# A new order for the lists of all five engines in a fused gated attention and ternary feed-forward kernel

## The chip, the core and the metric

The kernel runs on one core of a Trainium2 chip. The metric is device time in microseconds (us) of one execution, as the median of several. A core has five engines with instruction lists of their own that run in order and meet only at semaphores: TensorE (PE, matrix products into PSUM), VectorE (DVE), ScalarE (ACT), GpSimd (POOL, which does not read PSUM here) and SyncE (SP, which issues nearly all DMAs here).

## The reference

For each of 4 batch rows of 512 tokens of width 512 (cut to what matters; `_layernorm`, `silu` and `softmax` are the usual ones, the masks are data):

```python
def attention(ctx, mask, pad, qc, Wq, bq, Wk, bk):          # ctx 4 x 512 x 128
    q, k = ctx @ Wq.T + bq, ctx @ Wk.T + bk
    scores = (q @ k.T) * 128 ** -0.5 * qc                    # qc = layernorm(x): 512 x 512
    return softmax(where(mask | pad, -inf, scores))          # 512 x 512, added to x

def qlinear(x, w):                                           # eps = 1e-5
    ws = mean(abs(w)) + eps
    wq = clip(round(w / ws), -1, 1)                          # ternary weights
    xs = max(abs(x), axis=-1) / 127 + eps
    return (round(x / xs) @ wq.T) * xs * ws                  # 8-bit activations

def ffn(x):                                                  # 512 -> 2048 -> 512
    return qlinear(silu(qlinear(x, w_gate)) * qlinear(x, w_up), w_down)

x = x + tanh(g_xattn) * attention(ctx, mask, pad, layernorm(x), ...)
x = x + tanh(g_ffn) * ffn(layernorm(x))
```

## The kernel before

**Tiles and products.** The 2048 tokens are 16 tiles of 128, four to a batch row; tile t belongs to batch row t // 4. For each tile TensorE computes `score(t)` (one product in float32, 512 columns) and then, in float16, `gate(t, n)` and `up(t, n)` for four chunks n of 512 hidden columns and `down(t, quarter)` for four quarters of the hidden width. Each of these 192 steps is a group of four products of 128 x 128 by 512 columns. Ahead of them come `project_q(b)` and `project_k(b)`, four each.

**The weights.** Each of the three matrices is loaded in four chunks of 1 MB (`load_w(m, n)`, m = 0 gate, 1 up, 2 down). Absolute sums over all of it (`weight_abs`, mostly on ScalarE; `magnitude` with `magnitude_sum` for one gate chunk) meet in `weight_sum(m)` on TensorE and `weight_scale(m)` on DVE; only then can each chunk be scaled and rounded (`weight_round`) and clipped to ternary (`weight_bound`, all on DVE). The down matrix is staged where the gate matrix was, and x of batch rows 2 and 3 where the up matrix was.

**A tile's way.** Statistics (`stats1`), `score` and `mask_and_max` on DVE; per group of tiles `rstd` and `exp_bias` on GpSimd, `exp` on ScalarE, `valid_sums` on GpSimd and `gate_sums` on DVE; then `residual1` (x plus the gated softmax), `stats2`, `centre`, `absmax_x`, and per pair of tiles `std2`, `inverse_x` and `gate_scales`; then `quantise_x` and a transpose, which TensorE does for tiles 0 to 3 (`transpose_x` with `copy_xT`) and a DMA for the others. `silu` (ScalarE) reads the gate product and `product` (DVE) multiplies it by the up product; `absmax_hidden` in two halves, `inverse_hidden`, `quantise_hidden(t, h)` in two halves, a DMA transpose of each (`transpose_hidden`), the down products, `residual2` and `store`.

**What sets the order.** Each engine's list is written out by hand, step by step, at the end of its function; nothing is reordered at run time. Tables name the engine of a step for each tile: `RESIDUAL_BY`, `CENTRE_BY`, `QUANTISE_BY` and `HQ_BY` (V is DVE, P GpSimd, A ScalarE) and `SIGN_BY` for the rounding of weight chunks (V DVE, Q GpSimd, X ScalarE). PSUM holds two banks for gate products, three for up and two for down, so `gate` of the c-th chunk waits for `silu` of chunk c - 2 (`L1010`), `up` for `product` of chunk c - 3 (`L1026`), and `down` for `residual2` of two tiles earlier (`L1044`). On SP, a DMA that waits for a semaphore holds up everything behind it in the list.

Of the kernel before, what the change touches and what calls it, by code (L numbers as in the profile page):

```python
# [67 lines left out]
def flamingo_block(nc, x, ctxT, masks, params, w_gate, w_up, w_down, out):  # L68
    stack = ExitStack()
    with stack:  # L70
# [199 lines left out]
        HQ_BY = ['PA', 'AP', 'VP', 'PA', 'PV', 'VA', 'AP', 'VA', 'PA', 'VA', 'VP', 'PV', 'PP', 'AA', 'VV', 'AA']  # L270
# [45 lines left out]
        SIGN_BY = ['VQQQ', 'QXQX', 'QXVQ']  # L316
        BOUND_BY = ["VVVV", "VVVV", "VVVV"]
# [48 lines left out]
        def _(sp):  # L366
# [44 lines left out]

            load_ctx(0)
            load_x(0)
            load_x(1)
            load_ctx(1)
            load_masks()
            load_w(0, 2)
            load_w(0, 0)
            load_w(0, 1)
            load_w(0, 3)  # L420
            load_ctx(3)
            load_ctx(2)
            load_w(1, 0)
            load_x(2)
            load_w(1, 1)
            load_w(1, 2)
            load_w(1, 3)
            load_w(2, 2)
            load_x(3)
            load_w(2, 1)  # L430
            load_w(2, 0)
            load_w(2, 3)
            load_x(4)
            transpose_x(4)
            transpose_hidden(0, 0)
            transpose_x(5)
            transpose_hidden(1, 0)
            transpose_hidden(1, 1)
            transpose_x(6)
            transpose_hidden(0, 1)  # L440
            transpose_hidden(2, 0)
            transpose_hidden(2, 1)
            transpose_x(7)
            transpose_hidden(3, 0)
            transpose_hidden(3, 1)
            transpose_hidden(4, 0)
# [50 lines left out]
        def _(pool):  # L497
# [1289 lines left out]
```

## Time and profile before

| what | value |
|---|---|
| runs of the kernel (3) | median 215.94 us, 215.91 to 216.05 |
| profiled execution, first to last instruction (span) | 214.6 us |
| median of the runs less that span | 1.34 us |
| busy: PE, DVE, ACT, POOL | 200.7, 183.7, 115.9, 100.2 us |
| DMA | 32.84 MB, mean 153 GB/s |

The profiled execution has no time of its own beside its span; the runs' median stands for it. The profile lists how long each engine was busy, what ended each of its waits, and the clock that was granted to TensorE (1.00 is 2.4 GHz, 0.50 is 1.2 GHz). Product durations overlap, since products are pipelined: what counts is the distance of their starts.

### The profile page before, as it was taken

The numbers are of one execution on the slowest core, as the hardware profiler recorded it, in microseconds if no ns is written. First come the engines' busy times: TensorE is split into PE (matmuls) and PEld (weight loads), VectorE is DVE, ScalarE is ACT, GpSimd is POOL, SyncE is SP. The second block draws the span as 40 slices with busy tenths as digits, with TensorE's granted clock in tenths as the row PEclk, the third lists the DMA queues.
The fourth block names the chain that finished last, engine by engine and source line by source line (L and its number), as shares of the span: only waits on it lengthen the run. The fifth ranks groups of instructions, "written<-read, shape, count | busy, mean of one in ns | idle before, by whom it ended". The sixth has DMA issues, their size and how long they took to land.

```text
span 214.6 us, 2898 instructions
## 1 busy us (share of the span) xinstructions
PE 200.7 (94%) x862; PEld 90.5 (42%) x862; DVE 183.7 (86%) x378; ACT 115.9 (54%) x161; POOL 100.2 (47%) x152
## 2 busy tenths in 40 slices
PE   8766876999999999999999999999999999999993
PEld 7322322444443444444444444444444444444441
DVE  0898979999999999999999989979999899259921
ACT  2169789899599773396062354945243231334320
POOL 2437798934798955779632004427253019100000
PEclk9999579999999999999999999999999999999999
DMA  6999990189907153065236115308751932293692
GB/s 194 423 418 414 403 414 8 24 310 433 389 22 74 28 97 75 0 125 98 56 66 124 28 21 150 98 0 101 224 95 26 229 64 53 42 234 117 124 221 98
DMA packets 47360, 32.84 MB, mean 153 GB/s; under 512 B 40944, under 2 KB 41072, under 8 KB 45808
## 3 DMA queue, kind: packets, MB, share of 16 engines
q1 hardware_dynamic: 47200, 32.51, 53.1%
q10 hardware_dynamic: 144, 0.13, 0.5%
q8 instruction: 7, 0.11, 0.2%
q14 instruction: 9, 0.07, 0.1%
HBM read 18.48 MB, written 4.19 MB: 106 GB/s over the span
## 4 chain that ended last, share of the span: by engine, by line
PE 71%; DMA 11%; ACT 6%; POOL 5%; SPq 3%; issue 2%; DVE 1%; POOLq 0%
PE pD L1048 26%; PE pG L1012 22%; PE pU L1028 19%; DMA stage_b<-in_L_ffn_w_up 10%; PE pA L980 4%; POOL x L544 2%; ACT up_w L730 2%; ACT probs L753 2%; POOL probs L541 1%; DMA xqT<-xq 1%; SPq L388 1%; ACT up_w L736 1%; SPq L383 1%; ACT hid L786 1%; SPq L375 1%
## 5 line engine op out<-in xcount | busy, mean ns | idle before, releaser
L786 ACT ACTIVATE hid<-pG,act_g 128x512 f32<-128x512 f32 x64 | 42.9, 684 | 49.9 <-PE pG L1012 41.6
L1012 PE MATMUL pG<-gate_w,xqT 128*128 128x512 f16 x256 | 62.3, 379 | 2.1 <-ACT kT L749 1.8
L1028 PE MATMUL pU<-up_w,xqT 128*128 128x512 f16 x256 | 61.4, 379 | 0.0
L1048 PE MATMUL pD<-down_w,stage_b 128*128 128x512 f16 x256 | 60.2, 379 | 0.0
L1379 DVE TENSOR_TENSOR hid<-pU,hid 128x512 f32<-128x512 f32 x64 | 42.3, 682 | 8.4 <-ACT hid L786 6.3
L1012 PEld LDWEIGHTS pG<-gate_w,xqT 128*128 128x128 f16 x256 | 24.7, 98 | 33.6 <-issue 4.5
L1028 PEld LDWEIGHTS pU<-up_w,xqT 128*128 128x128 f16 x256 | 24.9, 98 | 31.7 <-issue 1.7
L1048 PEld LDWEIGHTS pD<-down_w,stage_b 128*128 128x128 f16 x256 | 25.0, 98 | 30.6 <-issue 0.6
L608 POOL TENSOR_SCALAR stage_b<-hid,inv 128x1024 f16<-128x1024 f32 x11 | 14.2, 1295 | 19.7 <-DVE inv L1397 19.7
L1388 DVE TENSOR_REDUCE am<-hid 128x1 f32<-128x1025 f32 x16 | 19.4, 1210 | 0.1
L1384 DVE TENSOR_REDUCE hid<-hid 128x1 f32<-128x1024 f32 x16 | 19.2, 1203 | 0.0
L793 ACT ACTIVATE stage_b<-hid,inv 128x1024 f16<-128x1024 f32 x12 | 13.6, 1143 | 9.2 <-DVE inv L1397 9.2
L753 ACT ACTIVATE probs<-probs,negb,rstd 128x512 f32<-128x512 f32 x16 | 12.8, 804 | 8.5 <-POOL negb L525 8.5
L980 PE MATMUL pA<-kT,qT 128*128 128x512 f32 x26 | 14.4, 636 | 0.8 <-DVE probs L1300 0.8
L601 POOL TENSOR_SCALAR out_scale<-den,act_e,down_k 128x1 f32<-128x1 f32 x16 | 5.8, 372 | 19.5 <-DVE den L1394 19.5
L571 POOL TENSOR_TENSOR xs<-den,resd 128x2 f32<-128x2 f32 x8 | 2.2, 279 | 22.3 <-DVE resd L1352 22.1
L1408 DVE SCALAR_TENSOR_TENSOR stage_b<-pD,out_scale,stage_b 128x512 f32<-128x512 f32 x8 | 6.0, 749 | 6.6 <-PE pD L1048 6.3
L1307 DVE CUSTOM_DVE_ANT_0 probs<-probs,mask_u 128x512 f32<-128x512 f32 x16 | 10.6, 689 | 0.0
L1346 DVE TENSOR_REDUCE am<-probs 128x1 f32<-128x512 f32 x16 | 10.5, 672 | 0.0
L541 POOL TENSOR_SCALAR probs<-probs,rsum,tanh_g 128x512 f32<-128x512 f32 x11 | 8.5, 770 | 3.1 <-DVE rsum L1313 3.1
L563 POOL TENSOR_SCALAR xq<-probs,inv 128x512 f16<-128x512 f32 x8 | 7.2, 902 | 3.6 <-DVE inv L1363 3.4
L544 POOL TENSOR_TENSOR x<-probs,x 128x512 f32<-128x512 f32 x6 | 8.2, 1373 | 0.5
(106 smaller groups left out, 243.6 us busy)
## 6 DMA issues: line engine op xcount, KB each, us to landing
stage_a<-in_L_ffn_w_gate SPq DMA_DIRECT2D x4, 1024.0 KB, 11.4
stage_b<-in_L_ffn_w_up SPq DMA_DIRECT2D x4, 1024.0 KB, 17.4
stage_a<-in_L_ffn_w_down SPq DMA_DIRECT2D x4, 1024.0 KB, 11.5
stage_b<-in_x SPq DMA_DIRECT2D x2, 1024.0 KB, 12.0
out<-x SPq DMA_DIRECT2D x8, 256.0 KB, 2.4
out<-stage_b SPq DMA_DIRECT2D x8, 256.0 KB, 2.2
ctx_s<-in_ctx SPq DMA_DIRECT2D x4, 256.0 KB, 10.2
x<-in_x SPq DMA_DIRECT2D x2, 512.0 KB, 5.2
```

What stands on the lines that cost most here:

```text
L544: pool.tensor_tensor(xt(t), probs_t, xt(t), ALU.add).then_inc(x2_pool, 1)
L608: pool.tensor_scalar(out16, part, inv2[:, t:t + 1], 1.0, ALU.mult, ALU.mult).then_inc(hq_pool, 1)
L753: act.activation(probs[:, t % NP, :], probs[:, t % NP, :], ACT.Exp, scale=rstd1[:, t:t + 1], bias=negb[:, t:t + 1], accum_out=sums[:, t:t ...
L786: act.activation(hid[:, t % NH, n * 512:(n + 1) * 512], pG[c % NG][:, :], ACT.Silu, scale=act_g[:, t:t + 1]).then_inc(silu_done, 1)
L793: act.activation(out16, part, ACT.Identity, scale=inv2[:, t:t + 1]).then_inc(hq_act, 1)
L980: pe.matmul(bank[:, :], qT[:, b % NQ, j * P:(j + 1) * P], kT[:, b % NQ, :], start=True, stop=True)\
L1012: ins = pe.matmul(pG[c % NG][:, :], xqT[:, t // TILES % 2, t % TILES, k, :], gate_w[:, n, k, :], start=k == 0, stop=k == KD - 1)
L1028: ins = pe.matmul(pU[c % NU][:, :], xqT[:, t // TILES % 2, t % TILES, k, :], up_w[:, n, k, :], start=k == 0, stop=k == KD - 1)
L1048: ins = pe.matmul(pD[t % ND][:, :], hidT[:, t % 2, k, :], down_w[:, k // KD, k % KD, :], start=k == 0, stop=k == KI - 1)
L1379: dve.tensor_tensor(part, pU[c % NU][:, :], part, ALU.mult).then_inc(prod_done, 1)
L1384: dve.tensor_reduce(hid[:, t % NH, I:I + 1], hid[:, t % NH, 0:1024], AX.X, ALU.max, apply_absolute_value=True).then_inc(am2_part, 1)
L1388: dve.tensor_reduce(am2[:, t:t + 1], hid[:, t % NH, 1024:I + 1], AX.X, ALU.max, apply_absolute_value=True).then_inc(am2_done, 1)
```

## The change

The lists of SP, GpSimd, ScalarE, TensorE and DVE are permuted, and some steps go to another engine by the tables. The products, the buffers and the arithmetic stay. `up_scales` gets a wait of its own for the scales it reads. The diff is 1248 lines long; shown are the tables, the added wait and, of each list, the parts up to the first pairs of tiles, with what is moved behind them told in words.

```diff
-        RESIDUAL_BY = 'VPPVPPPPPVPPPVVP'
-        CENTRE_BY = 'VPAAVAPAAPVAAVPA'
-        QUANTISE_BY = 'VPPPPPPPAPVAVVAV'
+        RESIDUAL_BY = 'VPPPPPPPPPPPPVPP'
+        CENTRE_BY = 'PPAAVAPAAAPVVVPV'
+        QUANTISE_BY = 'VPPPPPPPAVVPPVAV'
-        HQ_BY = ['PA', 'AP', 'VP', 'PA', 'PV', 'VA', 'AP', 'VA', 'PA', 'VA', 'VP', 'PV', 'PP', 'AA', 'VV', 'AA']
+        HQ_BY = ['PA', 'AP', 'PP', 'PP', 'AP', 'AP', 'PA', 'AV', 'AA', 'AP', 'PA', 'VV', 'VV', 'AV', 'AV', 'VV']
-        SIGN_BY = ['VQQQ', 'QXQX', 'QXVQ']
+        SIGN_BY = ['VQQQ', 'QXQX', 'QQQX']
             def up_scales(p):
                 t0, t1 = pair(p)
+                pool.wait_ge(xs_done, p + 1)
```

The SP list, before and after, up to the second DMA transpose:

```python
# before
load_ctx(0); load_x(0); load_x(1); load_ctx(1); load_masks(); load_w(0, 2); load_w(0, 0); load_w(0, 1); load_w(0, 3)
load_ctx(3); load_ctx(2); load_w(1, 0); load_x(2); load_w(1, 1); load_w(1, 2); load_w(1, 3)
load_w(2, 2); load_x(3); load_w(2, 1); load_w(2, 0); load_w(2, 3); load_x(4)
transpose_x(4); transpose_hidden(0, 0); transpose_x(5)
# after
load_w(0, 0); load_x(0); load_ctx(0); load_ctx(1); load_x(1); load_masks(); load_w(0, 2); load_w(0, 1); load_w(0, 3)
load_ctx(2); load_w(1, 0); load_x(2); load_ctx(3); load_w(1, 1); load_w(1, 2); load_w(1, 3)
load_w(2, 1); load_w(2, 0); load_w(2, 2); load_w(2, 3)
transpose_x(4); load_x(4); load_x(3); transpose_x(5)
```

Behind that SP issues stores earlier: `store(0)` ahead of `transpose_x(8)`, `store(2)` and `store(3)` ahead of `transpose_x(10)` (before: `store(0)` behind `transpose_x(11)`).

The ScalarE list up to the second group of exps:

```python
# before
tanh_gains(); k_copy(0); k_copy(1); exp(0); exp(1); weight_abs(0, 0); weight_abs(0, 1); weight_abs(0, 2); q_copy(1)
exp(2); exp(3); q_copy(2); weight_abs(1, 0); weight_abs(1, 1); k_copy(2); centre(2); centre(3); weight_abs(1, 2)
k_copy(3); weight_abs(1, 4); q_copy(3); silu(0, 0); silu(1, 0); weight_round(1, 1); silu(0, 1); silu(1, 1)
silu(0, 2); silu(1, 2); weight_round(1, 3); silu(0, 3); exp(4); exp(5); exp(6); exp(7); silu(1, 3); silu(2, 0); silu(3, 0)
# after
k_copy(0); weight_abs(0, 0); k_copy(1); q_copy(1); tanh_gains(); exp(0); exp(1); weight_abs(0, 1); weight_abs(0, 2)
exp(2); exp(3); silu_table(); q_copy(2); k_copy(2); weight_abs(1, 0); q_copy(3); k_copy(3); weight_abs(1, 1); silu(0, 0)
weight_abs(1, 2); silu(1, 0); weight_abs(1, 4); silu(0, 1); centre(2); silu(1, 1); silu(0, 2); centre(3); silu(1, 2)
weight_round(1, 1); silu(0, 3); weight_abs(2, 0); silu(1, 3); weight_round(1, 3); silu(2, 0); silu(3, 0)
exp(4); exp(5); exp(6); exp(7)
```

The GpSimd list from the first residual to the rounding of tile 4:

```python
# before
residual1(1); rstd(1); centre(1); exp_bias(1); std2(0); valid_sums(1); quantise_x(1); residual1(2); weight_round(0, 1)
weight_round(0, 2); std2(1); gate_scales(0); weight_round(0, 3); quantise_x(2); quantise_x(3); weight_round(1, 0)
rstd(2); exp_bias(2); weight_round(1, 2); valid_sums(2); gate_scales(1); up_scales(0); up_scales(1)
residual1(4); residual1(5); std2(2); residual1(6); residual1(7); quantise_x(4)
# after (rstd(1) now ahead of exp_bias(0))
residual1(1); exp_bias(1); centre(0); centre(1); std2(0); valid_sums(1); residual1(2); weight_round(0, 1); quantise_x(1)
gate_scales(0); residual1(3); weight_round(0, 2); weight_round(0, 3); std2(1); weight_round(1, 0); mask(2)
quantise_x(2); quantise_x(3); weight_round(1, 2); rstd(2); gate_scales(1); exp_bias(2); up_scales(0); valid_sums(2)
residual1(4); residual1(5); std2(2); quantise_x(4)
```

Behind it GpSimd's list has `weight_round(2, 0)`, `std2(3)`, `weight_round(2, 1)`, `quantise_x(6)`, `weight_round(2, 2)` where it had `std2(3)`, `weight_round(2, 0)`, `quantise_x(6)`, `quantise_x(7)`, `weight_round(2, 3)`.

The TensorE list from the first transpose to the first `up` groups:

```python
# before
transpose_x(0); transpose_x(1); score(4); score(5); project_k(3); project_q(3); gate(0, 0); score(6); weight_sum(1)
gate(1, 0); transpose_x(2); gate(0, 1); gate(1, 1); score(7); transpose_x(3); gate(0, 2); gate(1, 2); up(0, 0); up(1, 0)
# after
score(4); project_q(3); transpose_x(0); project_k(3); transpose_x(1); gate(0, 0); score(5); gate(1, 0); gate(0, 1)
score(6); gate(1, 1); weight_sum(1); gate(0, 2); gate(1, 2); gate(0, 3); gate(1, 3); up(0, 0); up(1, 0); transpose_x(2); score(7)
```

Further on, `up(8, 0)` follows `down(4, 0)`, `down(3, 3)`, where `gate(8, 0)` followed `down(4, 3)`; the last ten groups ahead of `down(15, 0)` are down products, where it was twelve. DVE's list is permuted to match: `weight_round(0, 0)` behind `inverse_x(0)`, `weight_bound(0, 0)` ahead of `score(4)`, `magnitude(3)` ahead of `score(2)`, and later steps accordingly.

## Rows read from the trace of the kernel before

**Rows 1.** Part 1 of the page: busy time, share of the span, instructions.

```profile
PE 200.7 (94%) x862; PEld 90.5 (42%) x862; DVE 183.7 (86%) x378; ACT 115.9 (54%) x161; POOL 100.2 (47%) x152
```

**Rows 2.** Busy time by stage: stretch, length, each engine, clock, DMA share, GB/s.

```profile
4.76:34.73 29.97, 20.74 (x47) 7.73 (x48) 25.90 (x60) 20.09 (x29) 19.97 (x28) 0.89 0.94 380
34.73:66.86 32.13, 31.70 (x144) 13.91 (x145) 31.38 (x69) 29.05 (x38) 23.26 (x32) 1.00 0.54 201
66.86:211.33 144.47, 144.46 (x656) 65.32 (x656) 125.55 (x249) 65.28 (x94) 55.75 (x83) 1.00 0.46 96
```

**Rows 3.** The chain that ended last, its final TensorE piece: start, length.

```profile
197.50 13.83 PE pD L1048 x64
```

**Rows 4.** TensorE in order of time: start, length, line, what, idle before.

```profile
4.76 1.25 PE L962 MATMUL pA<-ctx_s,params_s 128*128 128x512 f32 x2
...
15.50 3.71 PE L934 MATMUL pD<-hid,ones 128*128 128x512 f32 x8 [2.06 <-DVE hid L1424]
21.29 0.38 PE L947 MATMUL pD<-abs_part,ones 128*128 128x3 f32 x2 [2.08 <-ACT gate_w L730]
...
26.61 2.02 PE L980 MATMUL pA<-kT,qT 128*128 128x512 f32 x2
...
43.11 1.89 PE L1028 MATMUL pU<-up_w,xqT 128*128 128x512 f16 x8
```

**Rows 5.** Busy time by stretch of the head, columns as in rows 2.

```profile
0.00:4.00 4.00, 3.02 (x14) 3.03 (x15) 0.00 (x0) 1.28 (x1) 1.19 (x10) 1.00 0.50 122
4.00:6.00 2.00, 2.00 (x7) 1.25 (x7) 0.16 (x2) 0.20 (x1) 0.00 (x0) 1.00 1.06 409
6.00:22.00 16.00, 10.71 (x26) 4.19 (x25) 14.77 (x32) 9.64 (x14) 8.96 (x16) 1.00 1.03 418
22.00:24.00 2.00, 2.00 (x4) 0.57 (x2) 1.93 (x6) 1.41 (x4) 1.40 (x3) 0.54 0.99 374
...
28.00:30.00 2.00, 1.16 (x2) 0.30 (x2) 1.33 (x3) 1.73 (x1) 2.00 (x2) 0.76 1.04 434
```

**Rows 6.** Part 6 of the page: DMA issues, size each, median us to landing.

```profile
stage_a<-in_L_ffn_w_gate SPq DMA_DIRECT2D x4, 1024.0 KB, 11.4
...
ctx_s<-in_ctx SPq DMA_DIRECT2D x4, 256.0 KB, 10.2
x<-in_x SPq DMA_DIRECT2D x2, 512.0 KB, 5.2
...
xqT<-xq SPq DMA_TRANSPOSE x12, 2.6
```

**Rows 7.** DVE in order of time: the first statistics and first scores.

```profile
6.00 0.69 DVE L1290 BATCH_NORM_STATS2 st<-x 128x6 f32<-128x512 f32 x1 [1.38 <-DMA x<-in_x]
...
10.05 1.60 DVE L1300 SCALAR_TENSOR_TENSOR probs<-x,mv,pU 128x512 f32<-128x512 f32 x2
```

**Rows 8.** ScalarE in order of time: third gate sum, table load, exp(7).

```profile
19.23 1.91 ACT L730 ACTIVATE gate_w<-stage_a 128x2048 f16<-128x2048 f32 x1 [0.44 <-DMA stage_a<-in_L_ffn_w_gate]
...
46.61 1.28 ACT L753 ACT_TABLE_LOAD   x1
...
50.31 0.80 ACT L753 ACTIVATE probs<-probs,negb,rstd 128x512 f32<-128x512 f32 x1
```

**Rows 9.** GpSimd: groups by line (busy, mean ns, idle before), and one in time.

```profile
L541 POOL TENSOR_SCALAR probs<-probs,rsum,tanh_g 128x512 f32<-128x512 f32 x11 | 8.5, 770 | 3.1 <-DVE rsum L1313 3.1
L544 POOL TENSOR_TENSOR x<-probs,x 128x512 f32<-128x512 f32 x6 | 8.2, 1373 | 0.5
L594 POOL TENSOR_SCALAR gate_w<-stage_a,winv 128x2048 f16<-128x2048 f32 x3 | 5.9, 1967 | 0.0
...
26.99 1.58 POOL L544 TENSOR_TENSOR x<-probs,x 128x512 f32<-128x512 f32 x1
...
38.57 1.98 POOL L594 TENSOR_SCALAR up_w<-stage_b,winv 128x2048 f16<-128x2048 f32 x1
```

**Rows 10.** SP in order of time: load_x(3), and the first DMA transpose.

```profile
42.31 0.38 SPq L375 DMA_DIRECT2D stage_b<-in_x  x1
...
64.27 1.29 SPq L396 DMA_TRANSPOSE xqT<-xq  x1
```

More of the change, by code:

```diff
@@ L697, in _ @@
-            scale_out(6)
+            residual1(14)
+            std2(6)
+            up_scales(5)
             scale_out(7)
-            std2(6)
-            residual1(15)
+            quantise_x(12)
             gate_scales(6)
-            up_scales(5)
             up_scales(6)
@@ L1500, in _ @@
+            score(4)
+            stats2(2)
+            copy_xT(1)
+            weight_bound(0, 1)
+            stats1(6)
+            score(5)
+            stats2(3)
+            weight_abs(1, 3)
+            weight_bound(0, 2)
+            weight_scale(1)
+            weight_bound(0, 3)
+            stats1(7)
             absmax_x(2)
             absmax_x(3)
-            weight_abs(1, 3)
+            weight_bound(1, 0)
             inverse_x(1)
-            stats1(6)
-            weight_scale(1)
+            mask_and_max(4)
@@ L1563, in _ @@
-            product(4, 2)
-            absmax_x(6)
-            mask_and_max(8)
-            absmax_x(7)
-            score(9)
-            inverse_x(3)
-            weight_bound(2, 0)
-            product(4, 3)
-            weight_round(2, 2)
-            weight_bound(2, 1)
+            product(4, 0)
+            stats2(6)
+            weight_scale(2)
+            stats2(7)
+            stats1(8)
+            absmax_x(6)
+            product(4, 1)
+            score(8)
+            absmax_x(7)
@@ L1581, in _ @@
+            reciprocal_scale(2)
+            score(9)
+            stats1(10)
+            inverse_hidden(2)
+            mask_and_max(9)
+            score(10)
+            inverse_std2(3)
             stats1(11)
[L1582 removed]
             product(5, 0)
             mask_and_max(10)
[L1585 to L1591 removed]
@@ L1615, in _ @@
-            inverse_hidden(5)
-            stats2(10)
-            stats2(11)
-            stats1(12)
-            centre(10)
-            product(7, 0)
-            quantise_hidden(5, 0)
-            score(12)
             inverse_std2(4)
             product(7, 1)
+            residual2(2)
+            stats1(12)
             product(7, 2)
-            absmax_x(10)
-            absmax_x(11)
-            residual2(3)
-            inverse_x(5)
+            score(12)
+            stats2(10)
+            quantise_x(9)
@@ L1642, in _ @@
             inverse_hidden(6)
-            score(14)
+            residual2(3)
+            product(8, 2)
+            inverse_x(5)
+            quantise_x(10)
+            residual2(4)
+            product(8, 3)
+            inverse_std2(5)
+            absmax_hidden(7, 0)
+            stats1(14)
             stats1(15)
             mask_and_max(13)
-            mask_and_max(14)
-            inverse_std2(5)
-            product(8, 2)
-            product(8, 3)
-            absmax_hidden(7, 0)
```

687 lines of the change are left out of this document (338 added, 349 removed).

## Prediction, on record before the change was run

> **What bounds the kernel now.** I read the page first [rows 1]: TensorE is busy 94% of the span, far ahead of the next engine. The second view is the busy time by stage [rows 2]. It cuts the span where TensorE's work changes: up to 4.76 us warm-up products, up to 34.73 projections, scores and waits, up to 66.86 the gate and up products of tiles 0 to 3, then everything from `gate(4, 0)` on. After 34.73 the engine idles 0.43 us of 32.13, then 0.01 us of 144.47. Every edit of order behind that point therefore moves work in an already full queue: the count of products is the same before and after, so no order can shorten these stages, and it can only open gaps. A group of four products takes 0.864 us (13.83/16, [rows 3]), a score 0.86.
>
> The third view is TensorE's own line of time [rows 4]. What can be won lies ahead of 34.73: of 29.97 us the engine worked 20.74, at a mean granted clock of 0.89 [rows 2]. It waited 2.06 us for a DVE magnitude and 2.08 us for a ScalarE absolute sum. The fourth view is the clock and the bytes by stretch [rows 5]: the clock was 1.00 up to 22 us, 0.54 and lower behind the second of those gaps, and came back in 28 to 30 us. At half rate, which is 1.2 GHz, the score pair at 26.61 took 2.02 us [rows 4], twice what such a pair takes at full rate.
>
> So the new time is the start of `gate(4, 0)`, a point at which both orders have done the same products, plus 144.47 us, plus new gaps behind it, plus the last 3.27 us [rows 2]. Before: 66.86 + 144.47 + 3.27 = 214.6 us, the span. The runs' median, 215.94, lies 1.34 us above that span, and I add the same 1.34.
>
> **Later first loads.** The SP list now issues `load_w(0, 0)` and `load_x(0)` ahead of `load_ctx(0)`. That is 1024 + 512 + 256 KB = 1.84 MB [rows 6] instead of 0.26 MB. Bytes moved by 6.0 us: 0.49 + 0.82 = 1.31 MB [rows 5]; the other 0.53 MB at 418 GB/s end at 7.3 us. How much later the reader sees them: before, ctx 0 and x 0 (0.79 MB) were through at 4.7 by the same rows, and the statistics of x 0 began at 6.00 [rows 7], 1.3 later. So `project_q(0)` starts at 8.6 instead of 4.76 [rows 4], and TensorE idles 3.9 us in one piece behind its warm-up.
>
> Does the clock fall in that gap? The rows show it full behind one gap of 2.06 us and fallen behind a second of 2.08 [rows 4, 5]; this one is nearly as long as both. I take it that it falls and that the two projections run at half rate, 2 x 1.72 us, to 12.0; that it is back for the scores, because ahead of the rise before 30 us TensorE had also just worked through (26.61, [rows 4]). Bounds: no fall, which saves 1.7 us of this head, and a half rate that also takes `score(0)` and `score(1)`, which costs 1.7 more. The Trainium skill (TensorE: Matmul & The Clock Gate, section "Part 1: The HAM clock gate") says that the throttled state is the default and that activity releases it. By that rule the sum below stays, and the 215.3 us of a clock that holds drop out; the fall behind 22 us [rows 5] agrees with it.
>
> From there I follow the lists, by durations of the rows. `k_copy(0)` ends at 12.7 and the first score reaches DVE at 13.8, where it did at 10.05 [rows 7]: 3.75 us late. ScalarE then passes `k_copy(1)`, `q_copy(1)`, tanh and two exps, to 18.8, and `weight_abs(0, 1)` and `(0, 2)` at 1.9 each, to 22.6. It had ended them at 21.2 [rows 8], so 2.4 us of the delay are made up, as `weight_abs(0, 0)` now runs while the scores are awaited. `weight_scale(0)` is later still: `gate_sums(0)` at 20.2, `residual1(1)` on GpSimd 2.4 [rows 9], then two statistics, `centre(0)` (now GpSimd's) and an absmax lie ahead of it, so 24.3, where it had followed the sum that TensorE ended at 21.67 [rows 4]. Moving `centre(0)` costs nothing by itself, since `stats2(1)` runs beside it. `gate_sums(1)` comes at 26.4.
>
> **GpSimd's long stretch.** From 26.4 its list runs through `residual1(2)` 2.4, `weight_round(0, 1)` 1.95, `quantise_x(1)` 0.95, `gate_scales(0)` 0.8, `residual1(3)` 2.4 (moved here from DVE, where it is one instruction), `weight_round(0, 2)` and `(0, 3)` 3.9, `std2(1)` 1.15 and `weight_round(1, 0)` 1.95: 15.5, ending at 42.0. The three large kinds have rows [rows 9]; the residual pair is taken at 2.4, not at its mean of 2.14, as its adds took up to 1.58 in the head. Before, the last of these ended at 40.55 [rows 9]. DVE bounds that chunk in 0.65, so `up(0, 0)` starts at 42.75. It had started at 43.11 [rows 4]; so TensorE is 0.36 ahead, and as it has by then done two gate groups more, and one score and two transposes (0.34 each) fewer, 0.19 more: about 0.55 ahead. That is all that the early start of the gates (`q_copy(3)` and `k_copy(3)` no longer behind `weight_abs(1, 2)`; first gate at about 32.4 instead of 34.73) leaves. The early `silu_table()` moves a table load of 1.28 us [rows 8] on the same in-order engine and is worth nothing in the sum.
>
> **The second pair of tiles and batch 1.** `exp(4)` to `exp(7)` now stand behind `silu(3, 0)`, whose scale comes from `gate_scales(1)`, behind `weight_round(1, 2)` and `rstd(2)` on GpSimd. `mask(2)`, moved ahead of `quantise_x(2)`, puts 1.25 more on that list. I get 50.6 for that silu, then 1.28 for the table and 4 x 0.80: 55.1, against 51.1 before [rows 8]. Against this only `residual1(4)` and `(5)` stand ahead of `quantise_x(4)`, no longer all four: two pairs of 0.77 and 1.37, or 4.2 us, are taken off that chain [rows 9]. From 55.1: sums 0.6, two residuals 4.2, statistics 0.9, centring, two absmax and an inverse 2.4, quantising 0.7, transpose 2.6 [rows 6], thus 66.55, and `gate(4, 0)` at 66.65, 0.2 earlier than 66.86. TensorE's own queue reaches it at 66.45, so its lead of 0.55 and some waits of 0.2 to 0.3 on silus and products cancel here.
>
> **The x loads of batches 2 and 3.** The first was issued at 42.31, long before the first DMA transpose at 64.27 [rows 10]. Now `load_x(4)` and `load_x(3)` stand behind `transpose_x(4)`, whose issue takes SP 1.29 [rows 10]: out at 66.0, and 2.1 MB at 418 GB/s [rows 5] take 5.0 us, from about 67.1 to 72.1. `transpose_x(5)`, issued at 66.9, stands behind them; `gate(5, 0)` is due seven groups and a sum behind `gate(4, 0)`, at 72.85. If the transpose waits for these bytes, tile 5 is there at 73.5: a gap of 0.65. If it doesn't, at 69.5, and the gap is 0. I take 0.65, as transfers here seem to land in the order of their issue: the gate chunks, issued behind ctx, x and masks, took 11.4 us [rows 6]. The Trainium skill (DMA: Bandwidth & Descriptors, section "Queues, rings and completion order") says that each DMA engine consumes a ring's descriptors in order, which also gives the 0.65 and 216.7 us; without it the sum would be 216.05. No row of this trace shows a transpose behind a load. `stats1(8)` waits for `load_x(3)` to 73.0, half a microsecond, with products behind it on DVE that TensorE needs at 76.
>
> **Behind that.** Down chunks 0, 1 and 2 are now all rounded on GpSimd with `std2(3)` and `quantise_x(6)` among them (before: 0 and 3), so `gate(6, 0)` and `score(10)` are due within 0.5 us of their inputs. I take 0.3 for both, bounds 0 and 1. The other tables move little: DVE loses three residuals and a down rounding and gains a centring; GpSimd takes these, 3 x 2.14 and 1.97 [rows 9]. DVE's relief is worth nothing, since TensorE had no gap behind 66.86 [rows 2]. The stores come earlier on SP, `store(0)` ahead of `transpose_x(8)`, `store(2)` and `(3)` ahead of `transpose_x(10)`; each waits for its `residual2`, and the transposes queued behind wait with it. That costs nothing while the residual stands in DVE's list ahead of the rounding which the next transpose needs, as `residual2(3)` does ahead of `quantise_x(10)`; a late one would hold tiles 8 to 11, which is in the third rival's price. The wait added to `up_scales` is for `gate_scales` of the same pair, ahead of it on the same engine: nothing. At the end ten groups (8.6 us) lie between `up(15, 3)` and `down(15, 0)`; product, absmax, rounding and transpose need about 7: no gap.
>
> Sum: 214.6 - 0.2 + 0.65 + 0.3 = 215.35 us of span, with 1.34 around it **216.7 us**. With the 0.3 at its bounds of 0 and 1, the forecast's own range is 216.4 to 217.4.
>
> **The rivals.** First, faster: the array keeps 2.4 GHz through the 3.9 us gap. Then GpSimd's stretch begins 1.4 us earlier (k_copy(0) would end at 11.3), `gate(4, 0)` too, and all behind it: 215.3. It decides if `up(0, 0)` starts before 41.9. For it: the first gap of 2.06 us did nothing [rows 5]. Against it: the second did.
>
> Second, no change: the clock falls, but the transpose passes the loads and the rest is hidden, or the head is half a microsecond better than I follow it: 215.5 to 216.4, say 216.0. For it speaks that the same products are queued in both.
>
> Third, slower by more: the half rate lasts through the first scores (+1.7), 218.4, for which the six microseconds of low clock speak [rows 5]; or the x chain of batch 2 stalls. `up(8, 0)` now comes two groups (1.7 us) earlier in TensorE's queue than `gate(8, 0)` did, while its exps start near 95 by these steps, behind `silu(6, 2)`; if that slack is not there, all of it: 218.4.
>
> **The chances.** Measurement tells about 0.2% from no change, 0.43 us. Forecast (216.4 to 217.4) 0.32, first rival 0.29, second 0.21, third 0.18. Faster 0.29, same 0.21, slower 0.50. The range takes the faster case at its full price and a further 0.9 for the head's hand-followed steps, and the third rival: 214.4 to 218.8.
>
> **What would show it.** Right: `project_q(0)` near 8.6 with the clock at 0.5 behind it; `up(0, 0)` near 42.8; `gate(4, 0)` within 1 us of 66.9; a wait of TensorE for a DMA transpose at `gate(5, 0)`, with x bytes moving from 66 to 72. Wrong: the clock at 1.00 from 8 to 12 us; a first-up start before 41.9; gaps behind 80 us of over 1 us in sum.

## The result, and the profile after

The changed kernel takes 229.14 us, median of four runs (226.21 to 230.12), against 216.00 us for the kernel before (215.91 to 216.05) on the same chip: a ratio of 1.0525, 95% interval 1.0469 to 1.0582. Prediction: 216.7 us, range 214.4 to 218.8. The sign was right and the size was not. The ratio, and each loss given below, is taken over its two shorter executions (228.52 and 226.21, mean 227.4: 11.4 us over the kernel before); the profiled one, shown here, is the longest, 230.12.

Part 1 of the page, after (it answers to [rows 1]): TensorE is busy for 4.4 us more, GpSimd for 9.3 and DVE for 4.7, although DVE has six instructions fewer.

```profile
PE 205.1 (90%) x862; PEld 91.3 (40%) x862; DVE 188.4 (83%) x372; ACT 114.2 (50%) x158; POOL 109.5 (48%) x161
```

Busy time by stage, after, cut where TensorE does the same things as in [rows 2] (columns as there).

```profile
4.76:36.30 31.54, 20.64 (x44) 8.14 (x45) 23.79 (x51) 18.39 (x27) 17.94 (x26) 0.97 0.88 355
36.30:74.17 37.87, 35.25 (x148) 14.69 (x146) 34.67 (x69) 32.61 (x45) 26.67 (x31) 0.94 0.31 115
74.17:225.00 150.83, 145.38 (x657) 64.98 (x656) 129.22 (x253) 61.93 (x86) 63.75 (x96) 1.00 0.50 106
```

`gate(4, 0)` starts at 74.17 instead of 66.86, 7.31 us late, and the stage behind it takes 6.4 us more than 144.47. TensorE in order of time, after (it answers to [rows 4]: start, length, line, what, and in brackets the idle time before it and what ended it):

```profile
8.08 2.04 PE L966 MATMUL pA<-ctx_s,params_s 128*128 128x512 f32 x2 [3.32 <-DMA ctx_s<-in_ctx]
9.92 1.91 PE L974 MATMUL pG<-ctx_s,params_s 128*128 128x512 f32 x2
12.70 3.75 PE L984 MATMUL pU<-kT,qT 128*128 128x512 f32 x4 [0.87 <-ACT kT L756]
...
17.52 1.02 PE L966 MATMUL pG<-ctx_s,params_s 128*128 128x512 f32 x2
...
32.90 0.40 PE L994 MATMUL pD<-ident,xq 128*128 128x128 f16 x4 [2.52 <-DVE xq L1344]
...
35.91 0.61 PE L994 MATMUL pU<-ident,xq 128*128 128x128 f16 x4 [1.70 <-POOL xq L563]
36.30 1.91 PE L1016 MATMUL pG<-gate_w,xqT 128*128 128x512 f16 x4
...
48.97 1.89 PE L1032 MATMUL pU<-up_w,xqT 128*128 128x512 f16 x8 [1.01 <-issue]
...
53.74 1.04 PE L1032 MATMUL pU<-up_w,xqT 128*128 128x512 f16 x4 [1.16 <-DVE up_w L1454]
...
74.17 1.04 PE L1016 MATMUL pG<-gate_w,xqT 128*128 128x512 f16 x4
...
83.38 1.04 PE L1016 MATMUL pG<-gate_w,xqT 128*128 128x512 f16 x4 [2.85 <-DMA xqT<-xq]
...
106.11 1.02 PE L1052 MATMUL pD<-down_w,stage_b 128*128 128x512 f16 x4 [0.99 <-DMA stage_b<-stage_b]
...
169.08 1.04 PE L1016 MATMUL pG<-gate_w,xqT 128*128 128x512 f16 x4 [0.67 <-DMA xqT<-xq]
...
184.57 1.90 PE L1016 MATMUL pG<-gate_w,xqT 128*128 128x512 f16 x8 [0.64 <-ACT hid L793]
```

Read the lengths first. A pair of float32 products that takes 1.02 at 17.52 takes 2.04 and 1.91 behind the wait of 3.32 us, and the two first scores take 3.75 together: half rate from 8.08 to 16.3. A second low stretch follows two more waits, of 2.52 and 1.70 us: the gate group at 36.30 takes 1.91 for four products, which otherwise take 1.04. Here the clock by stretch shows it too (columns as in rows 2):

```profile
34.00:36.00 2.00, 0.30 (x3) 0.10 (x3) 1.97 (x6) 1.75 (x2) 2.00 (x3) 0.53 0.01 4
36.00:38.00 2.00, 2.00 (x8) 1.10 (x9) 1.97 (x6) 0.83 (x2) 1.75 (x4) 0.50 0.00 0
...
40.00:42.00 2.00, 2.00 (x8) 0.84 (x7) 1.97 (x4) 1.49 (x4) 2.00 (x2) 0.76 0.98 414
```

Behind `gate(4, 0)` the largest gap is the 2.85 us at `gate(5, 0)`, for the transpose of tile 5. SP in order of time shows that it was issued behind the two x loads:

```profile
71.60 1.29 SPq L396 DMA_TRANSPOSE xqT<-xq  x1
72.94 1.12 SPq L375 DMA_DIRECT2D stage_b<-in_x  x2
74.38 1.61 SPq L396 DMA_TRANSPOSE xqT<-xq  x1
```

It landed at about 83.4, 9.0 us after its issue, where the median of a transpose of x is 2.5 us. With 0.99, 0.67 and 0.64 us further on, 5.2 of the 6.4 us have a row.

DVE in order of time, after, and GpSimd beside it. The second `weight_bound` of the up matrix (`L1454`), alone 0.68 us, takes 2.36 beside a rounding on GpSimd, and a `mask_and_max` (`L1311`), alone 0.68, takes 1.75 beside a residual add:

```profile
20.96 0.68 DVE L1311 CUSTOM_DVE_ANT_0 probs<-probs,mask_u 128x512 f32<-128x512 f32 x1
...
23.34 1.75 DVE L1311 CUSTOM_DVE_ANT_0 probs<-probs,mask_u 128x512 f32<-128x512 f32 x1
...
27.37 0.68 DVE L1438 TENSOR_REDUCE wsum<-pD 128x1 f32<-128x512 f32 x1
...
37.08 0.68 DVE L1454 TENSOR_SCALAR gate_w<-gate_w 128x2048 f16<-128x2048 f16 x1
...
45.98 1.25 DVE L1350 TENSOR_REDUCE am<-probs 128x1 f32<-128x512 f32 x2
47.14 1.73 DVE L1454 TENSOR_SCALAR up_w<-up_w 128x2048 f16<-128x2048 f16 x1
...
51.32 2.36 DVE L1454 TENSOR_SCALAR up_w<-up_w 128x2048 f16<-128x2048 f16 x1
```

```profile
22.97 1.57 POOL L544 TENSOR_TENSOR x<-probs,x 128x512 f32<-128x512 f32 x1
...
44.76 2.33 POOL L595 TENSOR_SCALAR up_w<-stage_b,winv 128x2048 f16<-128x2048 f32 x1 [0.58 <-DVE winv L1444]
47.05 1.27 POOL L505 TENSOR_TENSOR mask_u<-masks_u 128x512 int32<-128x512 int32 x1
...
51.17 1.97 POOL L595 TENSOR_SCALAR up_w<-stage_b,winv 128x2048 f16<-128x2048 f32 x1
```

One row answers to the prediction's middle term: GpSimd's rounding of the first up chunk, at 44.76, had waited 0.58 us for `weight_scale(1)` on DVE (`L1444`). GpSimd had reached it at 44.2, and not at the forecast 40.05. Each long DVE step ends about half a microsecond after the GpSimd step that was in flight: 53.68 after 53.14, 48.87 after 48.32, 25.09 after 24.54.

### The profile page after: what moved, and what is told of

It reads as the page before. It is cut to its first block, busy times and chain, and to the rows that moved or that the text cites. A ratio compares the mean times of both kernels' runs of the same rounds, so it can differ in the third digit from the quotient of the medians.

```text
span 228.3 us, 2899 instructions
## 1 busy us (share of the span) xinstructions
PE 205.1 (90%) x862; PEld 91.3 (40%) x862; DVE 188.4 (83%) x372; ACT 114.2 (50%) x158; POOL 109.5 (48%) x161
## 4 chain that ended last, share of the span: by engine, by line
PE 40%; DVE 19%; POOL 16%; issue 11%; DMA 6%; ACT 4%; SPq 1%; DVEq 0%; POOLq 0%
PE pD L1052 14%; PE pG L1016 11%; PE pU L1032 9%; DVE hid L1383 4%; DMA stage_b<-stage_b 4%; DMA ctx_s<-in_ctx 3%; PE pA L984 3%; POOL down_w L595 3%; DVE probs L1311 2%; ACT probs L760 2%; POOL stage_b L609 2%; POOL xq L563 2%; DVE st L1332 2%; PE pU L984 2%; DVE am L1392 2%
## 5 line engine op out<-in xcount | busy, mean ns | idle before, releaser
L1016 PE MATMUL pG<-gate_w,xqT 128*128 128x512 f16 x256 | 64.3, 386 | 4.2 <-DMA xqT<-xq 3.5
L1032 PE MATMUL pU<-up_w,xqT 128*128 128x512 f16 x256 | 63.6, 379 | 2.2 <-DVE up_w L1454 1.2
L1052 PE MATMUL pD<-down_w,stage_b 128*128 128x512 f16 x256 | 61.3, 379 | 1.3 <-DMA stage_b<-stage_b 1.2
L602 POOL TENSOR_SCALAR out_scale<-den,act_e,down_k 128x1 f32<-128x1 f32 x16 | 6.9, 436 | 22.0 <-DVE den L1398 22.0
L609 POOL TENSOR_SCALAR stage_b<-hid,inv 128x1024 f16<-128x1024 f32 x11 | 12.9, 1177 | 9.2 <-DVE inv L1401 9.2
L1311 DVE CUSTOM_DVE_ANT_0 probs<-probs,mask_u 128x512 f32<-128x512 f32 x16 | 12.5, 790 | 0.0
L541 POOL TENSOR_SCALAR probs<-probs,rsum,tanh_g 128x512 f32<-128x512 f32 x14 | 10.7, 767 | 3.0 <-DVE rsum L1317 2.9
L1350 DVE TENSOR_REDUCE am<-probs 128x1 f32<-128x512 f32 x16 | 10.6, 676 | 1.1 <-ACT probs L765 0.8
L1294 DVE BATCH_NORM_STATS2 st<-x 128x6 f32<-128x512 f32 x8 | 5.4, 677 | 7.3 <-DMA x<-in_x 7.3
L563 POOL TENSOR_SCALAR xq<-probs,inv 128x512 f16<-128x512 f32 x9 | 8.0, 895 | 6.0 <-DVE inv L1367 6.0
L544 POOL TENSOR_TENSOR x<-probs,x 128x512 f32<-128x512 f32 x7 | 10.4, 1484 | 0.6
```

Of the source, the lines that this page charges most:

```text
L609: pool.tensor_scalar(out16, part, inv2[:, t:t + 1], 1.0, ALU.mult, ALU.mult).then_inc(hq_pool, 1)
L1016: ins = pe.matmul(pG[c % NG][:, :], xqT[:, t // TILES % 2, t % TILES, k, :], gate_w[:, n, k, :], start=k == 0, stop=k == KD - 1)
L1032: ins = pe.matmul(pU[c % NU][:, :], xqT[:, t // TILES % 2, t % TILES, k, :], up_w[:, n, k, :], start=k == 0, stop=k == KD - 1)
L1052: ins = pe.matmul(pD[t % ND][:, :], hidT[:, t % 2, k, :], down_w[:, k // KD, k % KD, :], start=k == 0, stop=k == KI - 1)
L1311: dve.tensor_tensor_reduce(probs[:, t % NP, :], probs[:, t % NP, :], mask_u8[:, b % 2, j * S:(j + 1) * S], BACK, NEG, ALU.subtract, ALU.ma ...
```

## The experiments

Each kernel ran beside the kernel before on the same chip (its medians: 215.73 to 216.31 us).

**The first loads: a_loads, b_loads, a_warm.** The changed kernel with its five first loads in the old order (gate chunk 0 stays ahead of chunk 2, which the kernel before loads first):

```diff
+            load_ctx(0)
+            load_x(0)
+            load_x(1)
+            load_ctx(1)
+            load_masks()
             load_w(0, 0)
-            load_x(0)
-            load_ctx(0)
-            load_ctx(1)
-            load_x(1)
-            load_masks()
             load_w(0, 2)
```

> The changed kernel with the five first loads of SP as they were (ctx 0, x 0, x 1, ctx 1, masks, then the gate chunks, chunk 0 first). Theory 1 (the late ctx 0 idles TensorE, the clock falls and the first scores run at half rate): project_q(0) starts near 4.8 us, the first score reaches DVE near 10, weight_round(1, 0) on GpSimd ends 2.5 to 4 us earlier than its 47.1, up(0, 0) starts near 45, and the kernel takes 225 to 226.5 us. Theory 2 (GpSimd's longer stretch and DVE steps that are stretched beside GpSimd decide the head): up(0, 0) stays behind 47.5 and the time stays above 227.5.

Measured: 224.10 us (223.30 to 224.44), ratio 1.0383 (1.0366 to 1.0400), 0.9 us below the range of theory 1: the loss falls from 11.4 to 8.4 us. TensorE in order of time: the projections and scores come at full rate, and `up(0, 0)` starts 5.6 us earlier than in the profiled execution of the changed kernel; the gaps behind it are as there.

```profile
4.55 1.47 PE L966 MATMUL pA<-ctx_s,params_s 128*128 128x512 f32 x2
...
7.97 1.98 PE L984 MATMUL pU<-kT,qT 128*128 128x512 f32 x4 [1.09 <-DVE qT L1462]
...
43.41 1.89 PE L1032 MATMUL pU<-up_w,xqT 128*128 128x512 f16 x8 [0.93 <-issue]
...
48.18 1.04 PE L1032 MATMUL pU<-up_w,xqT 128*128 128x512 f16 x4 [1.16 <-DVE up_w L1454]
...
77.66 1.89 PE L1016 MATMUL pG<-gate_w,xqT 128*128 128x512 f16 x4 [2.71 <-DMA xqT<-xq]
```

Nearly the same edit the other way, alone, on the kernel before (here gate chunk 0 also moves ahead of chunk 2):

```diff
-            load_ctx(0)
+            load_w(0, 0)
             load_x(0)
-            load_x(1)
+            load_ctx(0)
             load_ctx(1)
+            load_x(1)
             load_masks()
             load_w(0, 2)
-            load_w(0, 0)
```

> The kernel before with gate chunk 0 and x 0 loaded ahead of ctx 0 and ctx 1 ahead of x 1, as in the changed kernel, and nothing else. Theory 1: the late start passes through, 218.5 to 220.5 us, with first products at half rate. Theory 2 (the head of the kernel before has slack at that place, as ScalarE waits for later chunks anyway): 215.5 to 217 us.

Measured: 219.57 us (218.52 to 220.74), ratio 1.0160 (1.0137 to 1.0183), in the range of theory 1. The wait for ctx is 3.49 us and both projections run at half rate, as in the changed kernel (their lengths are 2.02 and 1.84, and here the granted clock reads 0.57 and 0.58 from 8 to 12 us); the scores are at full rate again. So this order costs 3.8 us by itself (215.73 beside it), and undoing it in the changed kernel gives back 3.0. Is it the bytes or the clock? The third kernel is the changed one with 22 warm-up products instead of 8, which only keep TensorE at work while it would wait:

```diff
-WARM = 8
+WARM = 22
```

> The changed kernel with 22 warm-up products instead of 8, so that TensorE is busy up to about 8 us; loads as changed. Theory 1 with the clock as its main part: the projections and first scores run at full rate (pairs 0.86 us apart, not 1.72), DVE sees the first score near 12.8 instead of 14.8, and the kernel is 1.5 to 3 us faster, 226 to 227.5. Rival (the late data alone costs it, the rate nothing): within 0.8 us of the changed kernel.

Measured: 223.84 us (223.30 to 224.37), ratio 1.0376 (1.0361 to 1.0392): 2.2 us below the expected range, and as fast as with the old order of loads, though ctx comes as late as ever.

```profile
8.21 1.10 PE L966 MATMUL pA<-ctx_s,params_s 128*128 128x512 f32 x2 [0.63 <-DMA ctx_s<-in_ctx]
9.14 1.02 PE L974 MATMUL pG<-ctx_s,params_s 128*128 128x512 f32 x2
```

So the clock is most of what the late loads cost. The lateness itself is not free: `up(0, 0)` starts at 45.06 here and at 43.41 in a_loads, 1.7 us later (5.6 at half rate), and the kernels end level because the wait at `gate(5, 0)` for the x loads is 1.40 here and 2.71 there. The fall of the clock was in the prediction; that it would be paid at the end was not.

**The x loads: a_x34, a_both.** The changed kernel with both x loads ahead of the first transpose:

```diff
-            transpose_x(4)
             load_x(4)
             load_x(3)
+            transpose_x(4)
             transpose_x(5)
```

> The changed kernel with load_x(4) and load_x(3) ahead of transpose_x(4), all else as changed. Theory (the transpose of tile 5 waits in the DMA rings behind 2 MB of x): the 2.85 us gap ahead of gate(5, 0) and the DVE wait of 2.6 us for x go, 225.5 to 227 us. Rival (the order is late anyway at that point, and the gap only moves to the next late input): within 1 us of the changed kernel's 229.

Measured: 225.84 us (224.50 to 226.65), ratio 1.0464 (1.0438 to 1.0491), in the expected range: the loss falls from 11.4 to 10.1 us. The gap at `gate(5, 0)` is gone, one of 1.49 us at `gate(4, 0)` has come, and from there to 90 us no other is over 0.3. Its profiled execution has the same wait of 3.3 us ahead of `project_q(0)` and the same two slow projections, but its first scores are at full rate:

```profile
12.72 1.96 PE L984 MATMUL pU<-kT,qT 128*128 128x512 f32 x4 [0.87 <-ACT kT L756]
...
46.74 1.89 PE L1032 MATMUL pU<-up_w,xqT 128*128 128x512 f16 x8 [0.93 <-issue]
```

`up(0, 0)` starts 2.2 us earlier than at 48.97. All lists are the same up to there, so that is what the half rate over the first two scores cost the profiled execution of the changed kernel. This is also the execution that meets the forecast's own condition, half rate over the projections alone; GpSimd's list in it, at the start of its long stretch and at the rounding of the first up chunk:

```profile
27.97 0.77 POOL L541 TENSOR_SCALAR probs<-probs,rsum,tanh_g 128x512 f32<-128x512 f32 x1 [0.39 <-DVE rsum L1317]
...
42.88 1.97 POOL L595 TENSOR_SCALAR up_w<-stage_b,winv 128x2048 f16<-128x2048 f32 x1
```

The rounding waits for nothing here: the scale was there at 42.16, so GpSimd's list came last, by 0.7 us. Both repairs together (a_loads and a_x34):

> The changed kernel with both load edits undone: the first loads as they were, and load_x(4), load_x(3) ahead of transpose_x(4). Theory 1 (two separate costs): from 224.1 us with the first loads undone, the gap of 2.7 us at gate(5, 0) goes and with it the half rate of the products behind it, 219 to 220.5 us. What is left over the kernel before, 3.5 to 4.5 us, then belongs to the other lists. Rival (the two overlap, other inputs are as late): 222 us or more.

Measured: 221.96 us (221.44 to 224.80), ratio 1.0273 (1.0254 to 1.0292). A miss, 1.5 us above the expected range and practically at the rival's 222: 5.8 us over the kernel before (216.13 beside it) lie in the other lists. In its profiled execution, the longest, `gate(4, 0)` waits 2.08 us for the transpose of tile 4.

**GpSimd's stretch: a_both_res3, b_res3.** The prediction let GpSimd's list, with `residual1(3)` on it, set the start of `up(0, 0)`. In a_both, that step back on DVE:

```diff
-        RESIDUAL_BY = 'VPPPPPPPPPPPPVPP'
+        RESIDUAL_BY = 'VPPVPPPPPPPPPVPP'
-            residual1(3)
```

with `residual1(3)` behind `quantise_x(0)` on DVE.

> As a_both, with residual1(3) back on DVE, behind quantise_x(0). Theory of the prediction (GpSimd's long stretch sets up(0, 0)): GpSimd's rounding of the gate chunks ends 2.4 us earlier, and as weight_scale(1) then limits weight_round(1, 0), 0.5 to 1.2 us of it reach the end. Rival (weight_scale(1) and DVE's own list limit it): within 0.3 us of a_both.

Measured: 225.84 us (225.02 to 226.89), ratio 1.0453 (1.0429 to 1.0478): 3.9 us slower than a_both, where it should have been faster. DVE in order of time shows the step itself (`L1326`) at 2.45 us instead of 0.74, beside a residual add on GpSimd, and a bound behind it at 1.80:

```profile
27.93 2.45 DVE L1326 SCALAR_TENSOR_TENSOR x<-probs,rgate,x 128x512 f32<-128x512 f32 x1
...
32.22 1.80 DVE L1453 TENSOR_SCALAR gate_w<-gate_w 128x2048 f16<-128x2048 f16 x1
```

TensorE idles 1.62 us ahead of its second transpose and 2.52 us ahead of its first gate, which starts as that bound ends (34.02); the clock reads 0.50 from 30 to 40 us, and `up(0, 0)` starts at 47.41. In a_both's profiled execution it was 43.67, with the first gate at 31.35 and a clock of 0.50 from 32 to 34 us. TensorE's first gate, then GpSimd's rounding of the first up chunk:

```profile
34.13 1.86 PE L1015 MATMUL pG<-gate_w,xqT 128*128 128x512 f16 x4 [2.52 <-issue]
...
43.20 2.33 POOL L595 TENSOR_SCALAR up_w<-stage_b,winv 128x2048 f16<-128x2048 f32 x1 [2.81 <-DVE winv L1443]
```

GpSimd, with a shorter list, waits 2.81 us for `weight_scale(1)`. In a_both it did not wait there: the scale was ready 0.7 us before GpSimd was. So 0.7 us is all that a shorter list could give, and the move made DVE's chain, not GpSimd's, the last. The opposite, in the kernel before: `residual1(3)` on GpSimd, behind `residual1(2)`.

> The kernel before with residual1(3) on GpSimd, behind residual1(2), and nothing else. Theory of the prediction (GpSimd's stretch is on the path of the head): weight_round(1, 0) ends some 2 us later than 40.55 and the kernel takes 216.8 to 218 us. Rival (slack behind it): 215.4 to 216.2 us.

Measured: 217.12 us (216.60 to 217.90), ratio 1.0050 (1.0033 to 1.0068), in the expected range: moving this residual costs 1.0 us. GpSimd's rounding of the first up chunk ends at 41.51 instead of 40.55, and `up(0, 0)` starts at 43.85 instead of 43.11, so here GpSimd's stretch is on the path, though not for the 2 us expected.

**DVE held by GpSimd: a_both_mask, a_both_lock, b_mask.** In a_both, `mask(2)` out of the way of the bound of the first up chunk:

```diff
             weight_round(1, 0)
-            mask(2)
             quantise_x(2)
             quantise_x(3)
             weight_round(1, 2)
+            mask(2)
```

> As a_both, with mask(2) behind weight_round(1, 2) in GpSimd's list instead of ahead of quantise_x(2). Theory (DVE's clipping of a chunk waits while a GpSimd instruction is in flight: 1.75 us beside mask(2), 2.36 beside weight_round(1, 2), 0.68 alone): the clipping of up chunk 0 falls to about 0.7 us, up(0, 0) starts about 1 us earlier and the kernel is 0.5 to 1.3 us faster than a_both. Rival (the long clippings have other causes): their durations stay and the time is within 0.3 us of a_both.

Measured: 222.50 us (221.98 to 224.09), ratio 1.0305 (1.0278 to 1.0331). The bound takes 0.69 instead of 1.75; the time does not follow. The mask now holds a `mask_and_max` (1.36):

```profile
42.22 0.69 DVE L1454 TENSOR_SCALAR up_w<-up_w 128x2048 f16<-128x2048 f16 x1
...
48.03 1.36 DVE L1311 CUSTOM_DVE_ANT_0 probs<-probs,mask_u 128x512 f32<-128x512 f32 x1
```

So both, mask and second bound, were moved away:

```diff
+            weight_bound(1, 1)
             score(6)
-            weight_bound(1, 1)
...
             weight_round(1, 2)
-            mask(2)
...
             centre(6)
+            mask(2)
```

> The kernel of a_both_mask (222.5 us) with two more moves: weight_bound(1, 1) one place earlier on DVE, ahead of score(6), and mask(2) on GpSimd where the kernel before has it, behind centre(6). Theory, that DVE's bounds and masks are held for as long as a GpSimd instruction is in flight: in a_both_mask the bound of up chunk 1 took 2.36 us beside weight_round(1, 2) (alone 0.68) and mask_and_max(5) 1.36 beside mask(2) (alone 0.69). Moved out of both, these give 0.7 to 1.5 and 0.69; the wait of 1.16 us at up(0, 1) falls below 0.5, the scores 6 and 7 come 1.5 us earlier to the exps of batch 1, and the whole takes 220.0 to 221.2 us. Rival, that GpSimd's list is simply too long and the bounds wait for its rounding anyway: the gap at up(0, 1) stays near 1.1 and the time at 222 to 222.8.

Measured: 222.15 us (221.95 to 222.49), ratio 1.0275 (1.0258 to 1.0291). The bound takes 1.15, the wait of 1.16 us at `up(0, 1)` is gone, and the time stays. `weight_round(1, 2)` on GpSimd (from 45.56) now holds the next `mask_and_max`, and ScalarE still waits for GpSimd's scales of tiles 2 and 3 ahead of the exps. DVE, then ScalarE in order of time:

```profile
43.88 1.15 DVE L1454 TENSOR_SCALAR up_w<-up_w 128x2048 f16<-128x2048 f16 x1
...
46.00 2.07 DVE L1311 CUSTOM_DVE_ANT_0 probs<-probs,mask_u 128x512 f32<-128x512 f32 x1
```

```profile
50.97 1.26 ACT L793 ACTIVATE hid<-pG,act_g 128x512 f32<-128x512 f32 x2 [2.18 <-POOL act_g L575]
...
53.54 0.81 ACT L760 ACTIVATE probs<-probs,negb,rstd 128x512 f32<-128x512 f32 x1
```

`gate(4, 0)` starts at 68.70 with no wait for its input, 1.84 us later than before, behind five waits of 0.19 to 0.69 us from 45 us on (1.77 in sum), and 0.94 us are lost at 85.69 for a transpose of x. Last, the holding by itself, in the kernel before: `mask(2)` directly behind `weight_round(1, 0)`.

> The kernel before with one step moved: mask(2) on GpSimd from behind centre(6) to directly behind weight_round(1, 0). It does the same work and nothing waits for it there. Theory of the held DVE: the two bounds of gate_w that run at 40.14 (1.54 for both) and the bound of up chunk 0 (0.68) meet the mask's 1.3 us, one of them takes 1.5 to 1.9 instead of 0.68, up(0, 0) starts 0.6 to 1.1 us after its 43.11, and the time is 216.2 to 217.0. Rival, no such holding: the bounds stay at 0.67 to 0.70 each, up(0, 0) at 43.1, and the time is that of the kernel before, 215.9 to 216.1.

Measured: 216.30 us (216.10 to 216.89), ratio 1.0008 (0.9998 to 1.0018). Two bounds of the gate matrix take 2.88 us; in the kernel before, the same two take 1.54:

```profile
39.45 2.88 DVE L1450 TENSOR_SCALAR gate_w<-gate_w 128x2048 f16<-128x2048 f16 x2
```

Yet `up(0, 0)` starts at 43.07, as in [rows 4]: the bound it waits for was 0.65 us later and still in time. The holding is real and here free.

**The later lists: mix_late, mix_late_act.** The lists of the kernel before up to `gate(4, 0)` and to `transpose_hidden(1, 1)`, `centre(6)`, `silu(3, 3)` and `product(3, 3)` on the other engines; behind these, what is left of the changed kernel's lists.

> The lists of the kernel before up to gate(4, 0) and their like on the other engines, and behind that point what is left of the lists of the changed kernel, with its tables for all tiles but residual 3 and centring 0. It tells how much of the loss lies in the lists behind gate(4, 0). Theory, that the loss lies ahead of that point, in the late x loads and in a few late inputs: gate(4, 0) at 66.9, no wait of over 0.3 us at gate(5, 0), four gaps of 0.2 to 0.7 us behind it (1.9 us in a_both_mask), and 217.3 to 218.3 us. If the later lists cost as little as the prediction had it (0.3 us): 216.0 to 216.5. If they carry most of the 5.8 us by which a_both is slower than the kernel before: over 219.5.

Measured: 219.18 us (218.92 to 220.60), ratio 1.0150 (1.0126 to 1.0175), 3.0 us over the kernel before, between two of the expected ranges. `gate(4, 0)` starts at 66.72; behind it two waits, 1.3 of the 3.0 us, have rows over 0.2 us:

```profile
158.17 1.04 PE L1013 MATMUL pG<-gate_w,xqT 128*128 128x512 f16 x4 [0.66 <-DMA xqT<-xq]
...
173.66 1.90 PE L1013 MATMUL pG<-gate_w,xqT 128*128 128x512 f16 x8 [0.64 <-ACT hid L791]
```

For the second, ScalarE stood at `quantise_x(14)` 4.43 us, for DVE, with `silu(13, 0)` queued behind it. Two steps moved:

```diff
-            silu(10, 2)
             exp(12)
             exp(13)
             exp(14)
             exp(15)
+            silu(10, 2)
...
-            quantise_x(14)
             silu(13, 0)
+            quantise_x(14)
```

> The kernel of mix_late (219.18 us) with two steps of ScalarE's list moved back by one place each: exp(12) to exp(15) ahead of silu(10, 2) and not behind it, and quantise_x(14) behind silu(13, 0) and not ahead of it. Theory, that the later lists lose their time by the place of these steps on ScalarE's in-order queue: the exps start 0.65 us earlier, the wait of 0.66 us for the transpose of tile 12 at 158 us falls below 0.2; silu(13, 0) no longer stands behind a rounding that waits 4.43 us for DVE, and the wait of 0.64 us at 173.7 us falls below 0.2. Time 217.8 to 218.5 us. Rival, that these waits come from DVE's list and only move on: both gaps stay over 0.5 us or come back elsewhere, 218.9 to 219.4 us.

Measured: 218.00 us (217.83 to 218.45), ratio 1.0080 (1.0066 to 1.0094): 1.2 us less, in the expected range. TensorE's wait for that silu has gone, so the queue behind `quantise_x(14)` was its cause. The exps came 0.83 us earlier, and the wait for the transpose of tile 12 only fell from 0.66 to 0.53: that half of the theory failed. The 1.7 us that are left over the kernel before (216.31 beside it) were not divided further. None of the twelve kernels beats the kernel before.

## Why the prediction was wrong

**Where the 11.4 us are.** Each loss is against the kernel before on the same chip. The order of the first loads, in the changed kernel: 3.0 (11.4 less the 8.4 of a_loads). The order of the x loads on top of that: 2.5 (a_both, 5.8). Lists behind `gate(4, 0)`: 3.0 (mix_late). The remaining 2.8 or so are the lists ahead of it, with the lateness that they hand on; this term is a difference and no run of its own, and no run divides it by moves.

**Later first loads: right in mechanism, wrong at its end.** `project_q(0)` came at 8.08 (8.6 forecast), the projections ran at half rate, which is what the first rival had denied. (The clock's column reads 1.00 from 8 to 12 us, the prediction's own sign of being wrong; the lengths decide, 2.04 and 1.91 us against 1.10 and 1.02 in a_warm.) But in the profiled execution the half rate also took `score(0)` and `score(1)`, the condition of the third rival; its price was 2.2 us and not 1.7. The forecast had the head end 0.2 us early, and b_loads shows 3.8 us for this one edit. The step that failed is the one that follows the delay by hand and lets later steps swallow it: `weight_scale(0)` was forecast at 24.3 and read its sum at 27.37; GpSimd's stretch ended at 47.09 and not at 42.0. Nor was this the rival's condition alone: in a_x34, with the scores at full rate, the sum was read at 25.75 and `up(0, 0)` started 4.0 us after the forecast 42.75. That TensorE meets two more waits (2.52 and 1.70 us) and a second low clock over the first gates was in no rival.

**GpSimd's long stretch: right chain, wrong sizes.** It was taken as what starts `up(0, 0)`, and in a_x34 and a_both it was, by 0.7 us; in the profiled execution of the changed kernel `weight_scale(1)` came last, by 0.58. The 4.0 us of a_x34 are in its terms: the stretch began at 27.97 and not at 26.4 (1.6), took 14.9 us up to the rounding of the first up chunk and not 13.65, which is the forecast 42.0 less 26.4 and the rounding's 1.95 (1.3), and from the end of that rounding to `up(0, 0)` it took 1.9 and not 0.75 (1.1), as the bound ran beside `mask(2)` and took 1.75 us and not 0.65. The durations of each engine's steps were taken from rows in which DVE and GpSimd did not hold each other up. Of this the Trainium skill (SBUF — State Buffer, section "SBUF: two separate sides") says that one pair of ports is shared as an exclusive lock between GpSimd and those VectorE instructions that run in a two-port mode or, against a GpSimd instruction that reads SBUF (the on-chip memory), have two inputs there: whoever starts first keeps it for a whole instruction. The trace agrees: a bound of 0.68 us takes 1.73 to 2.36 and ends about 0.5 us after the GpSimd step, while the two absolute maxima at 45.98 (`L1350`), beside `weight_round(1, 0)`, take 0.63 each. The runs add that removing a hold gains nothing where another step takes its place: a_both_mask, a_both_lock and b_mask all moved durations by 0.7 to 1.3 us and the time by none that helps.

**The second pair of tiles: half right.** `silu(2, 0)` behind `gate_scales(1)` was forecast at 50.6, and in a_both_lock, where the loads are the old ones, it started at 50.97; the exps ended at 56.75, 1.6 us later than forecast. That `gate(4, 0)` would be 0.2 us early did not follow even there (68.70): the forecast let TensorE's waits of 0.2 to 0.3 cancel against a lead of 0.55, and there were five of them, 1.77 us in sum. Which of the moved steps makes each of them was not tried.

**The x loads: right place, size off.** The gap at `gate(5, 0)` was forecast at 0.65 us behind exactly these two loads and measured 2.85. The term that was mis-sized is the time from the transpose's issue to its landing: 6.6 us forecast (66.9 to 73.5), 9.0 measured. The issue, 0.2 us behind `gate(4, 0)`, was as forecast. The bytes ahead of it were taken at 418 GB/s from their start; the DMA engines moved 140 GB/s from 74 to 76 us and 395 and 399 in the next two stretches of 2 us. Why they start slowly was not tried.

**Behind that: failed.** 0.3 us were taken for `gate(6, 0)` and `score(10)`, with a bound of 1; in mix_late the lists behind `gate(4, 0)` cost 3.0 us. In the changed kernel neither of the two named places waited, but three others behind `gate(5, 0)` did (0.99, 0.67 and 0.64 us), the last for a silu. In mix_late_act the like wait went when that silu no longer stood behind a rounding; the sum put such places at nothing because TensorE had no gap there before.

**Around the span.** 1.34 us were added, the median less the profiled span. The executions of all these kernels, the one before too, lie 1.8 us above their own spans (215.73 beside 213.9; 230.12 beside 228.3). The profiled execution of the kernel before was therefore probably some 0.5 us longer than its median (an estimate: 214.6 + 1.8 = 216.4), which the 1.34 takes off again: no error in a forecast of the median.

## What to carry to other kernels

An order that leaves TensorE idle early is paid twice, by the wait and by the half rate behind it; filling the wait with products that nobody reads (a_warm) here recovered as much as undoing the order. A full queue hides a late input only as far as its lead goes: count the lead at each step of a new order, because where the old one had no gap the new one can have many small ones. Where two chains end within 0.7 us of each other, as GpSimd's list and `weight_scale(1)` do here, cost both: shortening one gains no more than that. Of a DMA transpose, cost all bytes issued ahead of it on its queue, and of a VectorE step, what GpSimd does at that moment.

## What the runs showed of the hardware that was not expected

- A DMA transpose of x issued behind 2 MB of loads landed 9 us after its issue; the median of them was 2.5 us.
- The same wait of 3.3 us ahead of the first projection was followed by half rate up to 16.3 us in one execution (changed kernel) and up to 12.7 in another (a_x34). This is probably part of why one order of the lists gives times from 226.2 to 230.1 us; only one of those four executions has a trace.
- Over the first half-rate stretch the granted clock of the stretch reads 1.00 (0.97 for 4.76 to 36.30), while pairs of products take 1.91 to 2.04 us instead of 1.02; in the second, from 34 us on, it reads 0.50. The lengths of known products are the safer sign.
- GpSimd's residual adds are longer too: 1.48 us in the mean and 2.11 at 30.45, against 1.37 before [rows 9]. That DVE holds them there was not tried.
